# Attention: unread f32 products on TensorE before head 0's operands arrive and behind its score groups

### Which function is being tuned?

```python
def _L0_attn_b_ref(x, g_ln, Wq, Wkv, Wo):        # H = 16 heads, DH = 8
    xn = (x - mu) * jax.lax.rsqrt(var + EPS) * g_ln
    q = (xn @ Wq)...; k, v = jnp.split(xn @ Wkv, 2, axis=-1)
    dots = jnp.einsum('bhid,bhjd->bhij', q, k) * scale
    dots = jnp.where(causal, mask_value, dots)
    attn = jax.nn.softmax(dots, axis=-1)
    out = jnp.einsum('bhij,bhjd->bhid', attn, v)
    return out.transpose(0, 2, 1, 3).reshape(b, n, d) @ Wo
```

### What was edited?

Matmuls whose results nobody reads are added on TensorE, into one PSUM bank that is otherwise unused at that time. Ahead of the waits for the first three chunks of head 0's operands come 2, 2 and 1 products of 128x128 by 512 columns in f32 (`keep_warm`, which the kernel has and uses elsewhere). Behind each of the first 54 items (40 of head 0, 14 of head 1) comes a group of four f32 products of 128x32 by 128 columns (`unread`).

```diff
--- before.py
+++ after.py
@@ -1701,6 +1701,8 @@
                 t, kc = q_items[n]
                 use = item_use[NQ * h + n]
                 width = min(CH, (t + 1) * P - kc * CH)
+                if h == 0 and n in q_begins[:3]:
+                    keep_warm(pe, ps_o[:, 1, :], g, x[:, 0:TPC, :], (2, 2, 1)[q_begins.index(n)])
                 if h == 0 and n in q_begins:
                     pe.wait_ge(head0_loaded[q_begins.index(n)], 32)
                 if n == 0 and h == 0 and alibi:
@@ -1713,6 +1715,14 @@
                                      k_op[h % SLOT][0:NR, kc * CH:kc * CH + width], start=True, stop=True,
                                      skip_group_check=True)
                 last.then_inc(q_ready, 1)
+                if NQ * h + n < NQ + LEAD:
+                    unread(1)
+
+            def unread(times):
+                for _ in range(times):
+                    for r in range(4):
+                        pe.matmul(ps_o[32 * r:32 * r + 32, 1, 0:P], g["ident"][:, part(0, r)], x[:, 0, :],
+                                  start=True, stop=True, skip_group_check=True)
 
             def scores(b):
                 h, n = divmod(b, NK)
```

### Where does the old version spend its time?

The page is one execution under the profiler, slowest core; times in us unless marked ns, Lnnn a source line. Parts: engine busy times, 40 slices in busy tenths (PEclk is TensorE's granted clock), DMA queues, the critical chain, the costliest instruction groups (busy, mean ns, idle before and its releaser), DMA issues. The chain is left out here.

```text
span 1947.4 us, 49261 instructions
## 1 busy us (share of the span) xinstructions
PE 1826.1 (94%) x19070; PEld 1005.3 (52%) x19070; DVE 1566.8 (80%) x3442; ACT 1213.3 (62%) x2417; POOL 525.1 (27%) x524
## 2 busy tenths in 40 slices
PE   6899987999799999999999988999979999999987
PEld 2555564444355555555444435555544555555554
DVE  6999965666889998996656569999668999999855
ACT  4798624122278887887422247987443888888855
POOL 0799920000200000004000006999430000000042
PEclk9999998999699999999999999999996999999999
DMA  5122200210312222222031111222021232232200
GB/s 169 65 98 87 87 1 15 82 51 28 115 26 52 52 52 51 52 40 42 1 83 49 44 45 56 98 97 88 1 75 55 50 56 56 56 56 56 32 23 23
DMA packets 58309, 110.18 MB, mean 57 GB/s; under 512 B 18935, under 2 KB 28676, under 8 KB 56668
## 3 DMA queue, kind: packets, MB, share of 16 engines
q1 hardware_dynamic: 57788, 106.51, 21.1%
q10 hardware_dynamic: 288, 0.52, 0.1%
HBM read 90.38 MB, written 16.22 MB: 55 GB/s over the span
## 5 line engine op out<-in xcount | busy, mean ns | idle before, releaser
L1831 ACT ACTIVATE a_probs<-a_ps_k 128x512 f32<-128x512 f32 (+3 forms) x1280 | 599.3, 544 | 216.4 <-PE a_ps_k L1730 135.1
L1712 PE MATMUL a_ps_q<-a_k_op,a_q_op 84*32 84x512 bf16 (+7 forms) x5120 | 537.7, 366 | 22.5 <-DVE a_maxes L1892 9.6
L1895 DVE TENSOR_REDUCE a_maxes<-a_ps_q 128x1 f32<-128x512 f32 x768 | 504.4, 686 | 66.4 <-PE a_ps_q L1712 63.7
L1726 PE MATMUL a_ps_k<-a_q_op,a_k_op 87*32 87x512 bf16 (+7 forms) x5120 | 514.9, 352 | 3.4 <-ACT a_probs L1831 2.7
L1748 PE MATMUL a_ps_o<-a_probs,a_vh 128*32 128x512 f32 (+3 forms) x2752 | 316.7, 505 | 0.8 <-ACT a_probs L1831 0.8
L1712 PEld LDWEIGHTS a_ps_q<-a_k_op,a_q_op 72*32 72x32 bf16 (+1 forms) x5120 | 188.2, 97 | 170.3 <-DVE a_maxes L1895 69.4
L1726 PEld LDWEIGHTS a_ps_k<-a_q_op,a_k_op 75*32 75x32 bf16 (+1 forms) x5120 | 185.2, 96 | 128.7 <-ACT a_probs L1831 76.9
L1892 DVE CUSTOM_DVE_ANT_0 a_ps_q<-a_ps_q,all_c_mask_q 128x128 f32<-128x128 f32 (+3 forms) x512 | 248.3, 496 | 4.1 <-PE a_ps_q L1712 3.0
L1153 ACT ACTIVATE e_silu<-e_psg,all_me_b 128x512 f32<-128x512 f32 x128 | 87.8, 687 | 228.8 <-PE e_psg L1085 228.8
L1236 DVE SCALAR_TENSOR_TENSOR e_mid<-e_psv,all_me_b,e_silu 128x512 f32<-128x512 f32 x128 | 95.7, 749 | 127.6 <-PE e_psv L1087 123.7
L1976 POOL CAST a_max_parts<-a_neg_max 128x16 bf16<-128x16 f32 x32 | 6.3, 198 | 705.9 <-DVE a_neg_max L1900 705.9
(11 more groups left out here) (304 smaller groups left out, 2899.7 us busy)
## 6 DMA issues: line engine op xcount, KB each, us to landing
e_w_rows<-e_comb SPq DMA_DIRECT2D x64, 256.0 KB, 3.2
a_q_op<-a_q_parts SPq DMA_DIRECT2D x30, 288.0 KB
a_k_op<-a_k_parts SPq DMA_DIRECT2D x30, 288.0 KB
m0st_c_rows<-m_c_rows SPq DMA_DIRECT2D x16, 512.0 KB
m0st_later<-m_c_rows SPq DMA_DIRECT2D x16, 512.0 KB
m1st_c_rows<-m_c_rows SPq DMA_DIRECT2D x16, 512.0 KB
m1st_later<-m_c_rows SPq DMA_DIRECT2D x16, 512.0 KB
a_outputs<-a_o_sb SPq DMA_DIRECT2D x448, 18.0 KB
```

Source lines behind the costliest of these rows:

```text
L1712: last = pe.matmul(ps_q[32 * r:32 * r + 32, use % QB, 0:width], q_op[h % SLOT][0:NR, part(t, r)], k_op[h % SLOT][0:NR, kc * CH:kc * CH + w ...
L1726: last = pe.matmul(ps_k[32 * r:32 * r + 32, b % KB, 0:width], k_op[h % SLOT][:, part(j, r)], q_op[h % SLOT][:, c * CH + first:c * CH + fir ...
L1831: act.activation(probs[:, n % PSLOT, 0:width], ps_k[:, b % KB, 0:width], ACT.Exp).then_inc(exp_done, 1)
L1895: dve.tensor_reduce(found, bank, AX.X, ALU.max).then_inc(q_read, 1)
```

### How long did it take before?

| | before |
|---|---|
| median of 3 runs | 1952.58 us (1949.42 to 1953.58) |
| the profiled execution | 1949.34 us, its span 1947.4 us |
| mean granted TensorE clock | 0.969 |
| TensorE matmul busy | 1826.1 us (94%) |
| VectorE busy | 1566.8 us (80%) |
| ScalarE busy | 1213.3 us (62%) |

### What was predicted before the run?

VectorE was taken to bound the kernel where the change acts, TensorE only the first key-side stretch at half clock. 3 us back per attention, 6 in all, with nearly no added cost, gave 1946.6 us, range 1942.0 to 1952.5.

### Did it help?

The edit hardly moved the run time (-0.27%).

The kernel takes 1946.24 us in the median of 7 runs (1941.78 to 1950.15) against 1952.71 us (1949.42 to 1954.12) before: the ratio is 0.9973, with a 95% interval of 0.9963 to 0.9984, so 6.5 us less (3.1 to 7.2 by the interval). The profiled execution took 1943.78 us, with a mean granted clock of 0.989 where it was 0.969.

A forecast was written before the change was run, and what follows sets the result against it.

The forecast's parts named there:

- The path: Score groups: VectorE takes 684 ns per maximum, TensorE 0.43 us at half clock; TensorE bounds only from 537.7 and 1485.6 us.
- The price of the half clock in that stretch: First key-side scores: 7.0 and 8.2 us at half clock; at most 3.5 and 4.1 come back, 3 counted for each attention.
- The unread products keep the clock: Score groups of each attention: 54 added groups keep TensorE nearly full until the full clock returns.
- The cost of the products: Added TensorE work: group of four about 0.11 us at full clock, 0.21 at half; wide product 0.43 at full.
- still fits under 684 ns: Score item with its unread group at half clock: 0.43 + 0.21 = 0.64 us of TensorE, under VectorE's 684 ns maximum.
- The wide products fall in waits: Ahead of head 0's operand loads: five wide products per attention fall in waits of up to 2.2 us, nearly nothing on the path.

The follow-up runs named there:

- the four experiments: Changed kernel with wide products alone: 1953.12 us; groups alone: 1947.92; groups behind the last 26 items alone: 1948.94; no wide products ahead of the first load: 1947.19.
- the three other kernels with 24.2 us in both attentions: Changed kernel without wide products, groups behind the last 26 items: 1948.94 us; without wide products, all groups: 1947.92; without wide products ahead of the first load: 1947.19.

### Why was the prediction right?

The prediction was 1946.6 us, 6 us less than before; 1946.24 was measured, 6.5 less. The main cause is the clock with which TensorE begins the first scores with keys on the partitions: it was 0.50 of full before and is 1.00 now, and the time from head 0's maxima to head 1's, which holds this stretch, fell from 27.3 and 27.7 us in the two attentions to 24.2 in both. Its steps:

- **The path: VectorE bounds the search for the maxima, TensorE only the first key-side stretch.** This held. From VectorE's first maximum that needs the third load of operands to the end of head 0's maxima it took 15.73 us in either attention at half clock before the change, and 15.71 at full clock after it.
- **The price of the half clock in that stretch: 3 us in each attention, out of at most 3.5 and 4.1.** Measured: 3.1 and 3.5 us. VectorE's waits for TensorE between head 0's maxima and head 1's fell by the same, from 4.6 to 1.5 us and from 5.0 to 1.5. The half clock lasted 7.0 and 8.1 us in these stretches (8.2 in the prediction; the granted clock of 0.54 over the four us from 1490 puts its end at 1493.7). Their halves are 3.5 and 4.1 us; why 0.4 and 0.6 us of it did not come back is not shown.
- **The unread products keep the clock.** Held, and without it there is no gain. With the groups left out and only the wide products kept, the clock fell to 0.50 at about 515.9 us, the time from head 0's maxima to head 1's was 27.3 and 27.8 us and the kernel took 1953.12 us, nothing gained. With the groups alone, the clock fell at about 511.4 us, was back 3.4 us later, that time was 24.2 us in both attentions and the kernel took 1947.92 us. In the changed kernel the clock doesn't fall at all in this part, whereas the prediction spoke of the groups keeping TensorE full until it returns; for the end both are nearly the same, as these runs show.
- **The cost of the products was mis-sized by a factor of two.** The prediction had 0.11 us at full clock and 0.21 at half for a group of four 128-column f32 products, and 0.43 us for a wide one. They take 0.22, 0.43 and about 0.9 us. An f32 product is two instructions in the trace, and the predicted figures are those of one of the two. From 0.64 us of TensorE for a full item with its group at half clock it became 0.85 us (measured with the groups alone).
- **That an item with its group "still fits under 684 ns" was false at half clock, and would have been with 0.64 us too.** 684 ns is the length of one maximum, but they overlap and follow each other every 0.60 us. At full clock the products fit: 0.23 + 0.22 = 0.45 us. That this cost nothing in the changed kernel is luck: the prediction counted on filling at half clock until the clock returns, and here it never fell. Where the groups began at half clock, behind the last 26 items and without wide products, head 0's maxima took 1.3 and 1.6 us longer, and the kernel took 1948.94 us, 3.8 less than before.
- **The wide products fall in waits.** Held in the main. The first score group came 2.7 us after the start of the last projections with two of them ahead of it, and 2.3 to 2.4 (first attention) or 1.7 to 2.6 us (second) in the kernels without them, so up to 1.0 us of their 1.8 stood outside the wait. At the first score group that needs the second load this was gone in the first attention: it came 6.35 us after the start of the last projections, and 6.30 before the change.

The term that the prediction left out, the arrival of head 0's maxima, gives nothing clear: counted from the start of the attention it went from 43.1 to 42.0 us in the first and from 40.7 to 41.8 in the second, and over the four experiments it spread from 42.3 to 44.1 and from 41.9 to 42.6. One profile of each kernel doesn't resolve an effect of 1 us here.

That the median fell by 6.5 us, and the two times from head 0's maxima to head 1's by 6.6 in sum, is closer than the runs can tell: the gain of the median lies between 3.1 and 7.2 us (95%), and the three other kernels with 24.2 us in both attentions gained 3.8, 4.8 and 5.5.

What stays open: the medians of the four kernels that keep the groups, behind all 54 items or fewer, with and without wide products, lie between 1946.24 and 1948.94 us with overlapping 95% intervals, so what the wide products add to the groups (1.7 us by the medians) is not shown.

### What carries over to other kernels?

Look for the granted clock just where an engine-bound stretch of TensorE begins, not for its mean over the span: 7.0 and 8.1 us at half clock cost 3.1 and 3.5 us here, while 15.7 us under VectorE's bound came out the same to 0.02 us at half clock and at full. Unread work may then be put behind small matmuls ahead of that stretch; size it so that TensorE with it stays under the bounding engine's time per item, at full clock for certain and at half clock if it can, and read the time of an f32 product from all its instructions and the bounding engine's time from one start to the next (0.60 us here), not from the length of one instruction (684 ns). Test each part of such a change alone: here one part alone gave nothing and the other nearly all.

### What did the runs show of the hardware?

Before the change, score groups paced by VectorE followed each other from 515 to 537 us with waits of at most 0.3 us between them, and the clock stayed at 0.50; when the key-side scores kept TensorE busy without a wait from 537.7 us on, it rose 7.0 us later. With unread groups behind the score groups at half clock it rose 3.4 us after it had fallen (all the groups, no wide products) and 4.1 us after the first of them (groups behind the last 26 items alone). With wide products but no unread groups it was lost at 515.9 us, after waits of TensorE of 0.8 and 0.5 us; with groups but no wide products it was lost at 511.4, after a wait of 2.05 us for a load; with both it stood over the whole search. The two levels 0.50 and 1.00 are the two states, 1.2 and 2.4 GHz, that the Trainium skill tells of in TensorE: Matmul & The Clock Gate, section "What's actually happening"; no stretch here that lay clear of a change showed another.

The runs scatter (1941.78 to 1950.15 after the change), and the traces show something that can make a part of it: TensorE pauses of 1.4 to 1.7 us behind no event of the profile, in changing places. What TensorE waited for, before from 740 to 790 us:

```profile
PE a_ps_k L1730 <- issue: 1.7, 1, 1.7
```

and after from 1560 to 1840 us:

```profile
PE a_ps_q L1714 <- issue: 1.5, 1, 1.5
PE a_ps_k L1740 <- issue: 1.4, 1, 1.4
```

The 24.4 us from one head to the next were 1.9, 1.6 and 1.8 us longer where these fell, so a single profile of either kernel can't be read to 1 us by its span: the spans differ by 5.6 us, the medians by 6.5. Why they come is not known from these runs.
